# A fused eight-stage transformer kernel: where VectorE keeps its intermediates, and which engine prepares the weights

## The edit

VectorE's wide intermediates of both norms, of both quantize steps and of the rotation stay in the PSUM bank that held their input; only the last result of each goes to SBUF. All low parts of the weights are made by GpSimd, in halves of a piece, and ScalarE's rounding is halved with them. The key projection's bias is added by a matmul of one row, the key rows come first in the bank, and VectorE expands the keys for all heads in one instruction from PSUM. The magnitude sums are ten instead of four and lie elsewhere in VectorE's queue; ScalarE does the scaling and rounding of the low-bit weights, and VectorE clamps after it, into bf16; both come later in the queues. The sum of the two best gates is a reduce instead of an add.

```diff
-LOW_BY = "gggvgggvgggvgggvggggg"
+PARTS_OF_PIECE = 2
 TURNED = ((0, 3), (3, 7))
 ARENA = 3968
 BITS = 2 * D + 2 * P
 MATRICES = ((0, D), (D, P), (D + P, P), (D + 2 * P, D))
+SUMS = [(q, q + 1, 0, D) for q in range(Q)] + [(0, Q, D, P), (0, Q, D + P, P)] \
+    + [(q, q + 1, D + 2 * P, D) for q in range(Q)]
+SUMS_OF = ((0, 4), (4, 5), (5, 6), (6, 10))
...
 ORDER_TEXT = {
-    "sync": """
-        weight.0 weight.1 weight.2 weight.3 weight.4 weight.5 weight.6 weight.7 weight.8 weight.9 weight.10
-        weight.11 weight.12 weight.13 weight.14 weight.15 weight.16 weight.17 z:0 z:1""",
+    "sync": """z:0 z:1""",
     "gpsimd": """
-        pairs.1 pairs.2 weight.0 weight.1 k0:0 latw.1 weight.2 k0:1 weight.4 phase:0 weight.5 hp:0 weight.6
-        weight.8 norm0:0 hp:1 norm1:0 weight.9 weight.10 weight.12 norm0:1 weight.13 weight.14 norm1:1 weight.16
-        weight.17 weight.18 weight.19 weight.20 silu.0:0 silu.1:0 silu.0:1 silu.1:1""",
+        pairs.1 pairs.2 weight.0 weight.1 weight.2 weight.3 weight.4 weight.5 weight.6 weight.7 weight.8 weight.9
+        latw.1 phase:0 weight.10 weight.11 hp:0 weight.12 weight.13 weight.14 weight.15 weight.16 weight.17
+        hp:1 norm0:0 norm1:0 weight.18 weight.19 weight.20 norm0:1 weight.21 weight.22 weight.23 norm1:1 weight.24
+        weight.25 weight.26 weight.27 weight.28 weight.29 weight.30 weight.31 weight.32 weight.33 weight.34
+        weight.35 weight.36 weight.37 weight.38 weight.39 weight.40 weight.41 silu.0:0 silu.1:0 silu.0:1
+        silu.1:1""",
     "scalar": """
-        kernels.0 weight.0 weight.1 y0:0 weight.2 y0:1 latw.0 q0:0 k0:0 latw.1 soft0:0 q0:1 k0:1 turnp0:0
-        wide0:0 kernels.1 weight.3 weight.4 kernels.2 sum0:0 weight.5 soft0:1 turnp0:1 wide0:1 weight.6 phase:0
-        weight.7 sum0:1 hp:0 hs:0 phase:1 weight.8 ternary.0 f:0 sq.0:0 ternary.1 ternary.2 ternary.3 sq.1:0
-        gs.0:0 fs:0 hp:1 gs.1:0 hs:1 sq.0:1 f:1 sq.1:1 gs.0:1 fs:1 weight.9 gs.1:1 weight.10 weight.11 weight.12
-        xqT:0 weight.13 weight.14 v1:0 weight.15 qT1:0 weight.16 weight.17 xqT:1 soft1.0:0 soft1.1:0 pT1.0:0
-        v1:1 qT1:1 wide1:0 pT1.1:0 sum1:0 soft1.0:1 pT1.0:1 soft1.1:1 weight.18 pT1.1:1 weight.19 oqT:0
-        weight.20 wide1:1 sum1:1 zs:0 oqT:1 choose:0 silu.0:0 silu.1:0 zs:1 choose:1 silu.0:1 es.0:0 es.1:0
+        kernels.0 weight.0 weight.1 y0:0 weight.2 y0:1 weight.3 latw.0 q0:0 latw.1 weight.4 soft0:0 q0:1
+        turnp0:0 wide0:0 weight.5 kernels.1 weight.6 sum0:0 kernels.2 weight.7 soft0:1 turnp0:1 wide0:1 weight.8
+        phase:0 sum0:1 weight.9 weight.10 hp:0 hs:0 phase:1 weight.11 weight.12 f:0 sq.0:0 weight.13 sq.1:0
+        gs.0:0 fs:0 hp:1 gs.1:0 hs:1 weight.14 ternary.0 weight.15 ternary.1 ternary.2 weight.16 ternary.3 weight.17
+        sq.0:1 f:1 sq.1:1 gs.0:1 fs:1 gs.1:1 weight.18 weight.19 weight.20 xqT:0 weight.21 v1:0 weight.22 qT1:0
+        weight.23 xqT:1 weight.24 soft1.0:0 weight.25 soft1.1:0 pT1.0:0 weight.26 v1:1 qT1:1 wide1:0 weight.27
+        pT1.1:0 sum1:0 weight.28 soft1.0:1 weight.29 pT1.0:1 soft1.1:1 weight.30 pT1.1:1 weight.31 weight.32
+        oqT:0 weight.33 wide1:1 sum1:1 weight.34 weight.35 zs:0 weight.36 weight.37 oqT:1 weight.38 choose:0
+        weight.39 silu.0:0 weight.40 weight.41 silu.1:0 zs:1 choose:1 silu.0:1 es.0:0 es.1:0
         es.0:1 silu.1:1 es.1:1""",
     "vector": """
-        pairs.0 kernels.0 k0:0 latw.0 v0:0 vb0:0 latw.1 soft0:0 magnitude.0 sum0:0 k0:1 v0:1 kernels.1 weight.3
-        o0:0 vb0:1 soft0:1 x1:0 sum0:1 magnitude.1 kernels.2 magnitude.2 magnitude.3 o0:1 weight.7 x1:1 scales
-        hs:0 clamp.0 gs0:0 clamp.1 clamp.2 clamp.3 fs:0 gs.0:0 gs.1:0 hs:1 norm0:0 gs0:1 fs:1 norm1:0 gs.0:1
-        weight.11 gs.1:1 quant1:0 norm0:1 rope:0 km1:0 vb1:0 norm1:1 quant1:1 soft1.0:0 soft1.1:0 rope:1 sum1:0
-        km1:1 vb1:1 weight.15 soft1.0:1 o1:0 soft1.1:1 quant2:0 sum1:1 x3:0 o1:1 zs:0 quant2:1 choose:0 silu.0:0
+        pairs.0 kernels.0 k0:0 latw.0 v0:0 vb0:0 latw.1 soft0:0 sum0:0 k0:1 v0:1 kernels.1 o0:0
+        vb0:1 soft0:1 x1:0 sum0:1 magnitude.0 kernels.2 magnitude.1 magnitude.2 o0:1 magnitude.3 x1:1 magnitude.4
+        hs:0 magnitude.5 magnitude.6 magnitude.7 gs0:0 magnitude.8 magnitude.9 scales fs:0 gs.0:0 gs.1:0 hs:1
+        clamp.0 clamp.1 clamp.2 clamp.3 norm0:0 gs0:1 norm1:0 fs:1 gs.0:1 gs.1:1 quant1:0 norm0:1 rope:0 km1:0
+        vb1:0 norm1:1 quant1:1 soft1.0:0 soft1.1:0 rope:1 sum1:0
+        km1:1 vb1:1 soft1.0:1 o1:0 soft1.1:1 quant2:0 sum1:1 x3:0 o1:1 zs:0 quant2:1 choose:0 silu.0:0
         x3:1 zs:1 silu.1:0 choose:1 silu.0:1 es.0:0 es.1:0 silu.1:1 es.0:1 z:0 es.1:1 z:1""",
     "tensor": """
         kernels.0 latw.0 mix0:0 mix0:1 qk0:0 vt0:0 latw.1 vrep0:0 score0:0 qk0:1 kernels.1 vt0:1 turnp0:0
         kernels.2 sum0:0 val0:0 vrep0:1 score0:1 out0:0 turnp0:1 phase:0 sum0:1 val0:1 conv:0 out0:1 hturn:0
-        bitsum phase:1 latgate:0 up.0:0 up.1:0 conv:1 turnf:0 turns.0:0 turns.1:0 hturn:1 down:0 latgate:1
+        phase:1 latgate:0 up.0:0 up.1:0 bitsum conv:1 turnf:0 turns.0:0 turns.1:0 hturn:1 down:0 latgate:1
         up.0:1 up.1:1 turnf:1 turns.0:1 mix1:0 turns.1:1 down:1 turnx:0 qkv1:0 mix1:1 vrep1:0 turnk:0 turnq:0
         score1.0:0 score1.1:0 turnx:1 qkv1:1 turnp1.0:0 turnp1.1:0 vrep1:1 turnk:1 turnq:1 sum1:0 score1.0:1
         val1:0 score1.1:1 turno:0 turnp1.0:1 turnp1.1:1 turno2:0 val1:1 out1:0 sum1:1 cmix:0 turno:1 gate1:0
...
-    def piece(k):
-        first, _, _, n, width = pieces[k]
-        w = slice(first, first + n * width)
-        return stage[k % BUFFERS][:, 0:n * width], wh[:, w], wl[:, w]
-
-    def low_by(k):
-
-        return LOW_BY[k], LOW_BY[:k + 1].count(LOW_BY[k])
+    def half_piece(k):
+        first, _, _, n, width = pieces[k // PARTS_OF_PIECE]
+        half = n * width // PARTS_OF_PIECE
+        at = k % PARTS_OF_PIECE * half
+        w = slice(first + at, first + at + half)
+        return stage[k // PARTS_OF_PIECE % BUFFERS][:, at:at + half], wh[:, w], wl[:, w]
 
     def lows(engine, count):
 
-        for e in "gv":
-            if e in LOW_BY[:count]:
-                engine.wait_ge(w_low[e], LOW_BY[:count].count(e))
-
-    assert len(pieces) == len(LOW_BY)
+        engine.wait_ge(w_low, PARTS_OF_PIECE * count)
...
-                e, count = low_by(k - BUFFERS)
-                sp.wait_ge(w_low[e], count)
+                sp.wait_ge(w_low, PARTS_OF_PIECE * (k - BUFFERS + 1))
...
-            if name == "weight" and low_by(n)[0] == "g":
-                src, high, low = piece(n)
+            if name == "weight":
+                src, high, low = half_piece(n)
                 pool.wait_ge(S["w_high"], n + 1)
-                g.tensor_tensor(low, src, f32(high), ALU.subtract).then_inc(w_low["g"], 1)
+                g.tensor_tensor(low, src, f32(high), ALU.subtract).then_inc(w_low, 1)
             elif name == "latw" and n == 1:
...
-                src, high, _ = piece(n)
-                act.wait_ge(w_in[n % BUFFERS], 16 * (n // BUFFERS + 1))
-
-                if pieces[n][1] is t["g1"] and pieces[n][2] == 0:
+                src, high, _ = half_piece(n)
+                k = n // PARTS_OF_PIECE
+                act.wait_ge(w_in[k % BUFFERS], 16 * (k // BUFFERS + 1))
+
+                if pieces[k][1] is t["g1"] and pieces[k][2] == 0:
                     after(act, S, "up", NT - 1, 1)
-                if pieces[n][1] is t["u1"] and pieces[n][2] == 0:
+                if pieces[k][1] is t["u1"] and pieces[k][2] == 0:
                     after(act, S, "down", NT - 1)
                 copy(high, src).then_inc(S["w_high"], 1)
             elif name == "ternary":
                 first, width = MATRICES[n]
 
-                after(act, S, "rows_low", 0, CONDS - 1)
-                act.wait_ge(S["bits_rounded"], n + 1)
-                a.activation(ternary[:, :, first:first + width], bits[:, :, first:first + width], ACT.Identity,
-                             bias=minus_magic[:, 0:1]).then_inc(S["bits_out"], 1)
+                w = bits[:, :, first:first + width]
+                act.wait_ge(S["scales_made"], 1)
+                a.activation(w, w, ACT.Identity, scale=wscale[:, n:n + 1], bias=magic[:, 0:1])\
+                    .then_inc(S["bits_rounded"], 1)
...
-                a.activation(qT[0:HE0, i, :], bank("qk0", i)[0:HE0, 0:P], ACT.Identity,
-                             bias=p3[0:HE0, P3["bq"]]).then_inc(S["q0"], 1)
-            elif name == "k0":
-                a.activation(kT[0:HE0, i, :], bank("qk0", i)[HE0:2 * HE0, 0:P], ACT.Identity,
-                             bias=p3[HE0:2 * HE0, P3["bk"]]).then_inc(S["kT"], 1)
+                copy(qT[0:HE0, i, :], bank("qk0", i)[HE0:2 * HE0, 0:P]).then_inc(S["q0"], 1)
...
         def bit_scales():
             dve.wait_ge(S["bitsum"], 1)
+            for k, (lo, hi) in enumerate(SUMS_OF):
+                last = v.tensor_reduce(dequant[:, k:k + 1], bank("bitsum", 0)[:, lo:hi], AX_X, ALU.add)
+            last.then_inc(S["sums_read"], 1)
```

(117 more changed lines are left out.)

4 lines of the change are left out of this document (1 added, 3 removed), and 4 rows, old and new, of the table READ_BY.

## What the kernel has to compute

```python
x = x + L0_attn(L0_cond(x, cond))       # 8 heads of 8 wide; q, k, v have a bias
x = x + L0_ffn(L0_cond2(x, cond, side)) # L0_cond2: grouped convolution of 9 taps
x = x + L1_attn(L1_cond(x, cond))
x = x + L1_ffn(L1_cond2(x, cond))

def cond(x, e):          # att = softmax of a small network of e over 8 kernels
    return einsum('boi,bih->boh', einsum('bk,koi->boi', att, weight), x) + (att @ bias_k)[:, :, None]

def L0_ffn(h):
    gate = sum(top_k(h @ gate_w.T, 2))
    shared = (relu(h @ up_w) ** 2) @ down_w
    routed = ((h @ fc1_w) @ expert_w * gate) @ fc2_w
    return layernorm(shared + routed) * gamma + beta

def bitlinear(x, w):     # used for q, k, v and the output of L1_attn
    s = 127 / max(abs(x).max(-1), 1e-5);  xq = clip(round(x * s), -128, 127) / s
    r = 1 / max(abs(w).mean(), 1e-5);     wq = clip(round(w * r), -1, 1) / r
    return xq @ wq.T

def L1_attn(h):          # layernorm, bitlinear q k v, rope, softmax, bitlinear out
    ...

def L1_ffn(x):           # 16 experts of 56, the 2 best of a softmax
    return einsum('bei,hei,be->bh', silu(x @ g.T) * (x @ u.T), d, w)
```

## Where the time went without the edit

| | before |
|---|---|
| median of 3 runs | 183.56 us (183.43 to 184.78) |
| profiled execution, slowest core (core 7) | span 184.4 us |
| spans of the 8 cores | 176.7 to 184.4 us |
| PE busy | 141.5 us (77%) |
| VectorE (DVE) busy | 105.3 us (57%), 190 instructions |
| ScalarE (ACT) busy | 65.8 us (36%) |
| GpSimd (POOL) busy | 55.7 us (30%) |
| chain that ended last | PE 51%, DVE 26%, issue 9%, ACT 8%, DMA 4% |
| mean granted clock of the dies | 0.943 and 0.930 |

### Its profile

One profiled execution on the slowest core, in us unless ns is written; L12 is line 12 of the kernel. 1 busy time (PEld: TensorE's weight loads), 2 busy tenths in 40 slices (PEclk: granted clock), 3 DMA queues, 4 the chain that ended last, 5 costly groups with the idle time before them and its releaser, 6 DMA issues.

```text
span 184.4 us, 2137 instructions; the slowest of 8 cores (176.7 to 184.4 us)
## 1 busy us (share of the span) xinstructions
PE 141.5 (77%) x797; PEld 108.1 (59%) x797; DVE 105.3 (57%) x190; ACT 65.8 (36%) x120; POOL 55.7 (30%) x46
## 2 busy tenths in 40 slices
PE   0246999976998958999579471386649899999993
PEld 0245677852647727887356250265446788999881
DVE  0012105997979914070898999989981752642321
ACT  3052363354636693006711452235651121112210
POOL 4003292496616100030554829200092002201200
PEclk9999999996699996999969999589966999999999
DMA  5999999434550200000056250000700000000011
GB/s 127 273 278 314 321 334 314 161 114 145 196 166 40 100 0 4 0 0 0 0 155 197 59 204 0 0 0 2 282 0 4 0 0 2 4 0 0 0 57 57
DMA packets 6265, 18.01 MB, mean 98 GB/s; under 512 B 496, under 2 KB 752, under 8 KB 6128
## 3 DMA queue, kind: packets, MB, share of 16 engines
q1 hardware_dynamic: 5968, 15.69, 26.3%
q10 hardware_dynamic: 288, 2.21, 4.2%
HBM read 17.37 MB, written 0.52 MB: 97 GB/s over the span
## 4 chain that ended last, share of the span: by engine, by line
PE 51%; DVE 26%; issue 9%; ACT 8%; DMA 4%; POOL 0%; DVEq 0%; ACTq 0%
PE psum L162 10%; PE psum L164 10%; PE psum L163 10%; DMA ternary<-in_pack 4%; DVE arena L753 3%; DVE bit_stage L664 2%; PE psum L941 2%; DVE bit_stage L663 2%; PE psum L1134 2%; PE psum L877 2%; DVE arena L628 2%; PE psum L1142 1%; PE psum L1099 1%; PE psum L1158 1%; PE psum L950 1%
## 5 line engine op out<-in xcount | busy, mean ns | idle before, releaser
L370 POOL TENSOR_TENSOR w_low<-stage,w_high 128x1024 fp32r<-128x1024 f32 (+2 forms) x17 | 39.6, 2342 | 29.7 <-ACT w_high L413 29.6
L413 ACT ACTIVATE w_high<-stage 128x1024 fp32r<-128x1024 f32 (+2 forms) x21 | 20.4, 991 | 7.8 <-DMA stage<-in_g 5.2
L413 ACT ACTIVATE arena<-psum 128x512 f32<-128x512 f32 (+3 forms) x20 | 10.8, 541 | 31.5 <-PE psum L911 17.1
L162 PE MATMUL psum<-w_high,h_split 128*128 128x448 f32 (+2 forms) x56 | 20.9, 373 | 0.6 <-DVE h_split L714 0.6
L164 PE MATMUL psum<-w_high,h_split 128*128 128x448 f32 (+2 forms) x56 | 20.2, 361 | 0.0
L163 PE MATMUL psum<-w_low,h_split 128*128 128x448 f32 (+2 forms) x56 | 20.2, 361 | 0.0
L162 PE MATMUL psum<-w_high,inner_split 128*128 128x512 f32 x30 | 13.1, 435 | 3.2 <-DVE inner_split L731 3.2
L407 POOL TENSOR_TENSOR arena<-arena,choice 128x448 f32<-128x448 f32 x4 | 3.8, 938 | 31.1 <-DVE arena L846 31.1
L163 PE MATMUL psum<-w_low,inner_split 128*128 128x512 f32 x30 | 12.6, 418 | 0.0
L164 PE MATMUL psum<-w_high,inner_split 128*128 128x512 f32 x30 | 12.5, 416 | 0.0
L397 POOL TENSOR_TENSOR small<-small,minus_half 128x1 f32<-128x1 f32 x4 | 2.2, 556 | 33.9 <-DVE small L612 33.9
(11 more groups left out here) (206 smaller groups left out, 308.2 us busy)
## 6 DMA issues: line engine op xcount, KB each, us to landing
bit_stage<-in_bits SPq DMA_DIRECT2D x1, 2560.0 KB, 26.0
stage<-in_up SPq DMA_DIRECT2D x4, 512.0 KB, 16.9
stage<-in_down SPq DMA_DIRECT2D x4, 512.0 KB, 4.3
stage<-in_g SPq DMA_DIRECT2D x4, 448.0 KB, 4.0
stage<-in_u SPq DMA_DIRECT2D x4, 448.0 KB, 3.8
tables<-in_pack ACTq DMA_DIRECT2D x1, 1655.0 KB, 14.0
stage<-in_d SPq DMA_DIRECT2D x3, 512.0 KB, 3.6
tables<-in_pack SPq DMA_DIRECT2D x1, 566.0 KB, 27.5
```

The costliest lines, as they stand in the source:

```text
L162: pe.matmul(out, lhs[0], rhs[0], start=start, stop=False)
L370: g.tensor_tensor(low, src, f32(high), ALU.subtract).then_inc(w_low["g"], 1)
L413: copy = lambda dst, src, **k: a.activation(dst, src, ACT.Copy, **k)
```

## Measured

The edit cost 2.3% of the run time.

The changed kernel is slower. Its median is 188.2 us beside 183.56 us; the ratio of the runs is 1.023, with a 95% interval of 1.016 to 1.030. One of its five runs fell in a slower state of the chip (203.1 us, with a granted clock down to 0.79 on one die) and does not enter the ratio. The profiled execution of it took 186.4 us, with spans of 182.9 to 184.6 us on the eight cores. Of the kernel before, the profiled spans are spread more widely, 176.7 to 184.4 us, so the two pages look alike (184.6 and 184.4 us) although the median core went from 180.4 to 184.1 us.

The account below looks back on a forecast made before the run. VectorE's queue was taken to bound early attention, between up and down, and the norm and quantize steps. Terms summed to 13.8 us; 3.8 taken off left about 10, giving 173.5 us, range 168 to 180.

Parts of the forecast that it names:

- between up and down ... 3.4 us: Between up and down: the last ternary (rounding) pass leaves the chain, so ScalarE's squares need not queue behind it; 3.4 us.
- The rival named in the prediction: GpSimd's low parts become the wait: four more pieces, 13.4 us of queue, 188 us; slower by over 1% given 0.05.
- The early stage, 2.2 and 3.0 us: Early attention: the first magnitude sum, 2.2 us, and VectorE's weight low just before o0:0, 3.0 us, leave the chain.
- The 3.06 us gap: Gap before o0:0, mostly put down to the weight low VectorE makes just ahead; called 3.0 us of gain.
- The steps between SBUF tiles, 3.5 us for the layer norm and 1.7 for the last quantize step: Layer norm's second step saves 1.74 us for each of two tiles, 3.5; last quantize step, 2.48 to about 0.74, 1.7.

## Looking back

### Why the prediction was wrong

The forecast was 173.5 us, 10 us faster; measured were 188.2 us, slower by 2.3%. Below, ":0" and ":1" are the two tiles of rows, and up and down the two large products of the first feed-forward part on TensorE.

**The main cause.** ScalarE makes the high part of each weight piece, and from it GpSimd the low part. In its new queue the last four half pieces that down:0 needs stood behind the steps that split the convolution's output of the second tile (hs:1), and between them stood 5.6 us of rounding for low-bit weights that are needed more than 30 us later. Before the change these pieces stood ahead of that split. TensorE waited 9.5 us in front of down:0 for low parts, and then ran 5.9 us at a granted clock of 0.50. With those four halves moved up in ScalarE's queue, ahead of the split and the rounding, the same kernel took 175.96 us, a ratio of 0.961 to the kernel before in place of 1.023: 11 us, and down:0 began at 64.4 us in place of 74.8. Moved only ahead of the rounding and still behind the split, they gave back 2.0 us at down:0 and a ratio of 1.009, so the larger part is the place behind the split. Against the rival, that GpSimd had too much to do: in the slow kernel it stood idle for 6.95 us just before these halves, and with the halves moved up it was done with them at 63.25 us, where TensorE began down:0 at 64.7 (slowest core).

**The step that failed** was "between up and down ... 3.4 us", the gain from taking the last rounding pass out of the path there. The prediction looked at what left the path (that pass, in front of the squares on ScalarE) and not at where the passes went: behind them in the same queue were now the weight parts for the next product. In fact this stretch, from the start of up:0 to that of down:0, went from 14.4 us to 22.9. That is 8.5 us lost where 3.4 were to be gained, 11.9 of the 14.7 us between forecast and result. With the halves moved up it is 13.1 us, so even then the gain there is 1.3 us and not 3.4.

**The rival named in the prediction** gave 188 us by GpSimd's low parts becoming the wait, at 3.36 us for each of four more pieces. The wait was indeed for GpSimd's low parts, but that the time was nearly the same is luck, for the mechanism was another: it is the lateness of the high parts. The price was too high as well. Other pieces of that size took 2.35 us; the one of 3.36 us began at 57.07 us while a VectorE pass over an SBUF tile ran until 58.17. The four more pieces of work on GpSimd cost nothing that the runs show, but no run changed them alone.

**The early stage, 2.2 and 3.0 us**, was mis-sized. Magnitude sums and weight lows left VectorE's queue there, and up:0 began only 0.9 us earlier on the median core. The chain of the kernel before passed through them, but TensorE's own queue was just behind. The same stretch in the chain of the changed kernel has TensorE alone up to 40.8 us:

```profile
33.28 1.01 PE psum L916 x4
34.29 1.03 PE psum L958 x8
35.32 0.23 PE psum L981 x2
35.55 0.81 PE psum L912 x8
...
39.71 1.07 PE psum L1002 x2
```

The 3.06 us gap, counted as 3.0, was moreover one of the slowest core, whose up:0 began at 56.0 us where the median is 52.8. There TensorE waited 2.53 us for the step behind it; on four of the other cores it waited less than 0.3 us at that place.

**The steps between SBUF tiles, 3.5 us for the layer norm and 1.7 for the last quantize step**, were right in mechanism and too small in size. With the norms', quantize steps' and rotation's intermediates kept in PSUM and nothing else changed but the waits that this needs, the kernel before the change took 177.45 us, a ratio of 0.955, so 8.4 us came from it. The prediction left out the first norm's last step, 2.03 us on average and 0.75 after, though it works like the one it counted; of its 2.6 us for two tiles the second tile's 1.8 lay on the path. With it the sum is 7.0 us, less up to 0.8 for the three quantize steps that nothing had held up before (0.43 us, and 0.69 in PSUM); the rest of the 8.4, some 2 us, stays open. That a VectorE instruction with two SBUF inputs is held up by GpSimd reading SBUF is what the Trainium skill states in "SBUF — State Buffer", section "Who interferes with whom": the two share a read interface and the later one waits. The trace agrees: the layer norm's step began 0.13 us after GpSimd's subtraction and took 2.48 us, and with its input in PSUM it began 0.14 us after one and took 0.76. The last quantize step, with one large input and its output in SBUF, was held up as well: 2.47 us where it began 0.16 us after GpSimd's piece, 0.43 on the two cores where it came first.

**Put together**, in ratios of the kernel before: the PSUM part is worth 0.045, the late halves cost 0.062, and a step that down:1 needs (fs:1), placed behind the other tile's layer norm in VectorE's queue, about 0.010 (with that one swap put back the ratio was 1.012 in place of 1.023, intervals that just overlap). If the parts add, 0.027 is lost; measured was 0.023. So all low parts on GpSimd, the halves, ScalarE's rounding, the smaller magnitude sums, the gate sum and the bias by matmul together brought nothing that can be told from zero: the changed kernel with the halves moved up and the swap put back has 0.952 (0.939 to 0.965), the PSUM part alone 0.955 (0.948 to 0.961). Which of them gains and which loses was not tried.

### What to carry to other kernels

When work moves from one in-order queue to another, read what now stands behind it there, and ask for each item when its consumer needs it: passes that were needed more than 30 us later, and halves placed too late, turned a gain of 8 us into a loss of 4. An idle producer just before a late product (here 6.95 us) was the sign of a late hand-over and not of too much work; moving one line of a queue tests it. Where VectorE works between large SBUF tiles while GpSimd streams, try keeping the intermediate in PSUM, and count every such step, not only the two that the prediction named. It has a price where GpSimd is idle: the last quantize step took 0.43 us from SBUF undisturbed and 0.69 from PSUM.

### What the runs showed of the hardware

- An add of two single elements in SBUF took 2.16 us beside a GpSimd subtraction of 3.36 us and ended 0.02 us after it; the same add for the other tile, with GpSimd idle, took 0.16. As a reduce over the same two elements it took 0.16 us, and on all eight cores GpSimd was then at work on SBUF tiles.
- The wait in front of down:0 was paid for again afterwards: 5.9 us at a granted clock of 0.50, where the kernel with the halves moved up ran the same products at 1.00. In the kernel before, the slowest core also ran the first 3.1 us of down:0 at 0.51.
- Halving the pieces cost GpSimd some 0.2 us for a piece: 1.27 us for 512 columns, 2.35 for 1024. On ScalarE it was 0.62 us in place of 1.05, that is 23.9 us in all in place of 20.4.
